# Attention heads in a Trainium2 GNN kernel: another order of steps, and reciprocals carried by one transpose and a DMA

## The chip, the core and the metric

The kernel runs on one core of a Trainium2 chip (trn2). Its engines work through their own queues in order and meet at semaphores: TensorE (PE; its weight loads are PEld), VectorE (DVE), ScalarE (ACT), GpSimd (POOL) and SyncE (SP), which here only issues DMAs. The metric is the device time of one execution in microseconds; lower is better.

## What is computed

Four graph layers one after the other, each added to its input and layer-normalised, on `x` of 16 batches x 512 nodes x 64 features and a sparse 512 x 512 matrix `adj`. The change is in the second layer, a graph attention of eight heads:

```python
def gat_layer(x, graph, W, b):
    h = x @ W
    s = jnp.einsum('bnd,bmd->bnm', h, h) * graph
    s = jnp.where(s == 0.0, NEG_INF, s)
    a = jax.nn.softmax(s, axis=2)
    return jnp.einsum('bnm,bmd->bnd', a, h) + b
heads = jax.vmap(lambda W, b: gat_layer(flow_x, graph, W, b))(Wh, bh)
H, B, N, D = heads.shape
cat = jnp.moveaxis(heads, 0, 2).reshape(B, N, H * D)
x = jax.nn.leaky_relu(cat, negative_slope=0.01)
out = gat_layer(x, graph, W_out, b_out)
```

The eight heads of a batch are taken two at a time. 128 (batch, head) units are so 64 pairs. A head's scores are made as (x M) x^T with M = W W^T, its output as (a x) W + b.

## The kernel before

The heads run in one loop that every engine unrolls for itself: `for g in range(HSTEPS + HTAIL)` with `i, t = divmod(g, 4)`. Step g does row tile t (128 of the 512 nodes) of pair i, for both heads; 256 steps hold scores, and HTAIL = 15 more finish what is behind. Sixteen steps are one batch. All work that belongs to a pair is spread over later steps by conditions on t and g % 16, so the order of each engine's queue is written out by hand.

In a step, in TensorE's order: six score matmuls into banks 0 and 1 (L953 to L957), after VectorE has reduced the step before (`h_mx`); at t=3 the map Z of the pair two back (L968, banks 6 and 7; it reads `pxn`); eight 128x128 transposes of the exponentials of two steps ago into banks 2 and 3 (L752, a helper that all transposes share); at t=0 the features of the next pair (L934, L935, bank 7, which will be `hr` and `hl`); at t=1 four transposes of `rcd` into bank 6; at g % 16 = 10 the sides, that is the transposes of the next batch's x (bank 6); at g % 16 = 14 the fold of finished outputs (L1002, bank 6); one part m of the weighted sum of pair ia (L1012, bank 4; m = 0 at t=2, then t=3, t=0, t=1); at t=1 G, the output product of the pair three back (L1022, bank 5).

VectorE: reduction of the scores with their maxima (L1318), at t=0 the leaky relu `lr` of Z's output (L1323), at t=2 `pxn` = weighted sum x reciprocals (L1331; the trace calls this tile z), then `ex` (L1337), at t=1 the low half of the features (L1304, `hl`) and the reciprocals of the exponentials' sums (L1347); at g % 16 = 10 the low half of the sides (L1299, `xl`).

ScalarE: copies of the transposed tiles out of PSUM (L671), at t=3 Z's output plus bias (L680), the exponentials (L691), at t=0 the high half of the features (L653, `hr`), at t=1 the copy of the spread reciprocals from bank 6 to `rcbc` (L700), and a few copies once a batch (L648 sides, L707 `gT2`, L716 `G`).

GpSimd: three small operations a step on the maxima (L458, L459, L463: `ng`, the bias of the exponentials), at t=2 `copy_reciprocals` (L436: 8 columns spread to 128x512 `rcd`), once a batch the doubled x (L428).

The reciprocals of pair j so go: VectorE (t=1 of step group j+1), GpSimd (t=2), TensorE and ScalarE (t=1 of group j+2), VectorE's `pxn` (t=2). SP has loaded all inputs by then and waits for the output.

Of the kernel before, what the change touches and what calls it, by code (L numbers as in the profile page):

```python
# [5 lines left out]
ALU = mybir.AluOpType  # L6
ACT = mybir.ActivationFunctionType
AX = mybir.AxisListType
F32 = mybir.dt.float32
# [17 lines left out]
HTAIL = 15  # L27
# [15 lines left out]
def gnn_stack_program(nc, x, adj, iv, W1, b1, W2, b2, Wh, bh, Wo, bo, W_l2, W_l3, a_l3, bias_l3, out):  # L43
    with ExitStack() as ctx:
# [99 lines left out]
        zz = hf  # L144
        pb = sb("pb", [P, 2, 2])
        pn = sb("pn", [P, 2, 2])

        with ExitStack() as heads_only:
            xd = heads_only.enter_context(nc.sbuf_tensor("xd", [P, 2, T, 2, D], F32))
            rcd = heads_only.enter_context(nc.sbuf_tensor("rcd", [P, T, 2, D], F32))  # L150
            gT2 = heads_only.enter_context(nc.sbuf_tensor("gT2", [P, N], F32))
# [68 lines left out]
        h_rcd = sem("h_rcd")  # L220
        h_rcb_pe = sem("h_rcb_pe")
# [90 lines left out]
        def _(sp):  # L312
# [24 lines left out]

            for c in range(CHUNKS):
# [8 lines left out]
        def _(pool):  # L347
# [83 lines left out]
            def copy_reciprocals(j):  # L431

                pool.wait_ge(h_rcp, j + 1)
                if j >= 1:
                    pool.wait_ge(h_rcb_pe, j)
                pool.tensor_copy(rcd[:, :, :, :], h_rc[:, j % 2, :, :].rearrange("p u t -> p t u").unsqueeze(3)  # L436
                                 .to_broadcast([P, T, 2, D])).then_inc(h_rcd, 1)

            def heads_pool():
# [13 lines left out]
                for g in range(HSTEPS + HTAIL):  # L453
# [10 lines left out]
                    if t == 2 and 0 <= i - 1 < PAIRS:  # L464
                        copy_reciprocals(i - 1)
# [22 lines left out]
        def _(act):  # L488
# [155 lines left out]
            def heads_act():  # L644
# [16 lines left out]
                for g in range(HSTEPS + HTAIL):  # L661
                    i, t = divmod(g, T)
                    if 0 <= g - 2 < HSTEPS:
# [5 lines left out]
                        for h in range(2):  # L669
                            act.wait_ge(h_T, 2 * (g - 2) + h + 1)  # L670
                            act.copy(pT_all[:, iq % 2, h, :, tq * P:(tq + 1) * P],  # L671
                                     banks[2 + h][:, :].rearrange("p (m c) -> p m c", m=T)).then_inc(h_pt, 1)
                    if t == 3 and 0 <= i - 2 < PAIRS:
# [27 lines left out]
                    if g % 16 == 10:  # L701
                        bg = (g - 26) // 16
                        if 0 <= bg < B:
                            act.wait_ge(h_G, 4 * bg + 4)
                            if bg >= 1:
                                act.wait_ge(h_gn_pe, bg)
                            act.copy(gT2[:, :], banks[5][:, :]).then_inc(h_gev, 1)  # L707
                        if g // 16 + 1 < B:
                            side_high(g // 16 + 1)
                    if g % 16 == 14:  # L710
                        bg = (g - 30) // 16
                        if 0 <= bg < B:
                            act.wait_ge(h_gn_pe, bg + 1)
                            if bg == 0:
                                act.wait_ge(s_normed, CHUNKS)
                            act.copy(G[:, bg * T * D:(bg + 1) * T * D], banks[6][:, 0:T * D]).then_inc(h_gn, 1)  # L716
# [33 lines left out]
        def _(pe):  # L750
# [170 lines left out]
            def heads_pe():  # L921
# [20 lines left out]
                for g in range(HSTEPS + HTAIL):  # L942
# [36 lines left out]
                    if t == 0 and i + 1 < PAIRS:  # L979
# [4 lines left out]
                    if t == 1 and 0 <= i - 2 < PAIRS:  # L984
                        ir = i - 2
# [422 lines left out]
```

## Time and profile before

| | |
|---|---|
| median of 3 runs | 1715.11 us (1699.75 to 1721.76) |
| profiled execution | 1721.86 us, its span 1720.1 us |
| granted TensorE clock over the span | 0.925 |
| busy: TensorE matmuls / VectorE / ScalarE / GpSimd | 1511.6 / 1216.5 / 1114.4 / 570.4 us |
| first and last reduction of the heads (L1318) | 194.0 and 1232.7 us |

```profile
PE   6999598998989989999899899899979995699992
DVE  3343777777778777777777777777645888846676
ACT  3222477777777778777777777777745673467781
POOL 1100334344444344344334344444233551411010
PEclk9999699999999999999999999999966997868885
```

Each digit is a fortieth of the span, the busy share in tenths, for PEclk the granted clock. The flat part from the fifth slice to the twenty-eighth is the loop of the heads. A busy share is an average; which wait ends last in each step has to be read from the waits and the timeline.

### The profile page before, as it was taken

How to read it: one execution, taken by the hardware profiler on the slowest of the kernel's cores; microseconds unless marked ns; L12 is line 12 of the kernel's file. 1: busy time of each engine (PE TensorE's matmuls, PEld its weight loads, DVE VectorE, ACT ScalarE, POOL GpSimd, SP SyncE). 2: the span in 40 equal slices, each digit the busy share in tenths (PEclk: the TensorE clock that was granted, in tenths of full speed). 3: DMA queues.
4: the chain of work that ended last, by engine and by line, in shares of the span. 5: the costliest groups of instructions: out<-in, count | busy, mean ns of one | idle time of the engine just before them, and what ended most of it. 6: DMA issues, size and time to landing. Idle time of an engine off the chain costs nothing.

```text
span 1720.1 us, 28535 instructions
## 1 busy us (share of the span) xinstructions
PE 1511.6 (88%) x8508; PEld 932.9 (54%) x8508; DVE 1216.5 (71%) x2906; ACT 1114.4 (65%) x2449; POOL 570.4 (33%) x1130
## 2 busy tenths in 40 slices
PE   6999598998989989999899899899979995699992
PEld 5666344444544444444444444444447774578882
DVE  3343777777778777777777777777645888846676
ACT  3222477777777778777777777777745673467781
POOL 1100334344444344344334344444233551411010
PEclk9999699999999999999999999999966997868885
DMA  8000000000000000000000000000000000000002
GB/s 147 1 1 0 1 1 1 1 1 1 1 1 1 1 1 1 1 1 1 1 1 1 1 1 1 1 1 1 1 1 1 1 1 1 1 1 1 0 2 49
DMA packets 30731, 10.09 MB, mean 6 GB/s; under 512 B 29056, under 2 KB 30080, under 8 KB 30592
## 3 DMA queue, kind: packets, MB, share of 16 engines
q1 hardware_dynamic: 28608, 7.75, 2.4%
q8 instruction: 67, 1.10, 0.3%
q10 hardware_dynamic: 1984, 0.66, 0.2%
q14 instruction: 72, 0.59, 0.1%
HBM read 6.30 MB, written 2.10 MB: 5 GB/s over the span
## 4 chain that ended last, share of the span: by engine, by line
issue 36%; POOL 24%; PE 18%; DVE 6%; ACT 2%; POOLq 0%; DVEq 0%; ACTq 0%
POOL pb L458 7%; POOL pn L459 7%; PE bank L887 7%; PE bank L752 5%; POOL ng L463 5%; POOL rcd L436 4%; PE bank L858 2%; PE bank L857 1%; DVE X L1105 1%; PE bank L866 1%; PE bank L868 1%; DVE mean L1103 1%; DVE X L1124 1%; DVE vare L1110 1%; DVE v_st_all L1131 1%
## 5 line engine op out<-in xcount | busy, mean ns | idle before, releaser
L1318 DVE CUSTOM_DVE_ANT_0 sc<-bank,A 128x512 f32<-128x512 f32 x512 | 332.9, 688 | 204.7 <-PE bank L957 204.2
L691 ACT ACTIVATE pr<-ex,ng 128x512 f32<-128x512 f32 x512 | 366.8, 722 | 134.2 <-POOL ng L463 132.4
L752 PE MATMUL bank<-ident,pr 128*128 128x128 f32 x2560 | 382.0, 290 | 3.4 <-ACT pT_all L671 1.6
L752 PEld LDWEIGHTS bank<-ident,pr 128*128 128x128 f32 x2560 | 289.8, 147 | 155.5 <-issue 98.0
L671 ACT COPY pT_all<-bank 128x512 f32<-128x512 f32 x512 | 275.1, 592 | 119.2 <-PE bank L752 119.1
L1337 DVE SCALAR_TENSOR_TENSOR ex<-sc 128x512 f32<-128x512 f32 x512 | 331.8, 690 | 0.0
L458 POOL TENSOR_SCALAR pb<-mx 128x2 f32<-128x2 f32 x256 | 131.0, 512 | 590.4 <-DVE mx L1318 589.3
L1012 PE MATMUL bank<-pT_all,xd 128*64 128x512 f32 x1024 | 278.6, 621 | 44.1 <-DVE z L1331 42.9
L953 PEld LDWEIGHTS bank<-x_st_all,hr 64*128 64x128 f32 x512 | 48.3, 185 | 213.6 <-issue 205.3
L887 PE MATMUL bank<-hb,pT_all 128*128 128x64 f32 x1024 | 156.1, 307 | 0.4 <-ACT pT_all L604 0.4
L887 PEld LDWEIGHTS bank<-hb,pT_all 128*128 128x128 f32 x1024 | 153.9, 231 | 0.7 <-ACT pT_all L604 0.6
L459 POOL TENSOR_SCALAR pn<-mx 128x2 f32<-128x2 f32 x256 | 136.9, 535 | 0.0
L953 PE MATMUL bank<-x_st_all,hr 64*128 64x512 f32 x512 | 129.3, 501 | 5.7 <-DVE mx L1318 4.2
L390 POOL TENSOR_SCALAR ng<-mx 128x1 f32<-128x1 f32 x128 | 52.7, 412 | 236.6 <-DVE mx L1229 210.2
L604 ACT COPY pT_all<-bank 128x512 f32<-128x512 f32 x128 | 75.0, 586 | 58.3 <-PE bank L752 58.2
L1012 PEld LDWEIGHTS bank<-pT_all,xd 128*64 128x64 f32 x1024 | 52.4, 135 | 102.0 <-ACT pT_all L671 53.9
L463 POOL TENSOR_TENSOR ng<-pb,pn 128x2 f32<-128x2 f32 x256 | 96.0, 375 | 21.3
L955 PE MATMUL bank<-x_st_all,hl 64*128 64x512 f32 x512 | 102.1, 395 | 0.0
L957 PE MATMUL bank<-x_st_all,hr 64*128 64x512 f32 x512 | 101.9, 394 | 0.0
L968 PE MATMUL bank<-z,v_st_all 64*128 64x512 f32 x256 | 68.8, 611 | 37.1 <-DVE x_st_all L1299 29.9
L691 ACT ACTIVATION_READ_ACCUMULATOR pr<-ex,ng 128x1 f32 x512 | 99.4, 194 | 0.0
L1323 DVE SCALAR_TENSOR_TENSOR hf<-hf 128x512 f32<-128x512 f32 x128 | 82.5, 687 | 6.5 <-ACT hf L680 6.5
(168 smaller groups left out, 2274.8 us busy)
## 6 DMA issues: line engine op xcount, KB each, us to landing
G<-in_x_dram SPq DMA_DIRECT2D x4, 512.0 KB, 9.3
X<-in_x_dram SPq DMA_DIRECT2D x4, 512.0 KB, 6.8
out_dram<-X SPq DMA_DIRECT2D x16, 128.0 KB, 2.2
A<-in_adj_dram SPq DMA_DIRECT2D x4, 256.0 KB, 4.5
v_st_all<-in_L_gnn_Wh_dram ACTq DMA_DIRECT2D x4, 128.0 KB, 5.9
wo_all<-in_L_gnn_W_out_dram SPq DMA_DIRECT2D x1, 256.0 KB, 2.9
ex<-in_L_gnn_W_dram ACTq DMA_DIRECT2D x4, 32.0 KB, 7.5
bh_col<-in_L_gnn_bh_dram SPq DMA_DIRECT2D x8, 0.5 KB, 2.1
```

Of the source, the lines that this page charges most:

```text
L458: pool.tensor_scalar(pb[:, f, :], mx2[:, f, :], 0.0, GROW, ALU.is_equal, ALU.mult).then_inc(h_pb, 1)
L459: pool.tensor_scalar(pn[:, f, :], mx2[:, f, :], -GROW, None, ALU.mult).then_inc(h_pb, 1)
L463: pool.tensor_tensor(ng2[:, f, :], pb[:, f, :], pn[:, f, :], ALU.add).then_inc(h_ng, 1)
L671: act.copy(pT_all[:, iq % 2, h, :, tq * P:(tq + 1) * P], banks[2 + h][:, :].rearrange("p (m c) -> p m c", m=T)).then_inc(h_pt, 1)
L691: act.activation(pr[:, 2 * f + h, :], ex[:, 2 * f + h, :], ACT.Exp, bias=ng2[:, f, h:h + 1], scale=-GROW, accum_out=h_ls[:, i % 2, h, t:t ...
L752: return pe.transpose(to, of, ident[0:parts, 0:parts])
L887: mm = pe.matmul(banks[6 + slot][:, part * D:(part + 1) * D], pT[:, slot, m, part * P:(part + 1) * P], hb[:, slot, m, 0:D], start=(m == 0) ...
L953: pe.matmul(banks[h][:, :], hr[side[h], par, tile], xh[bp][side[h], :], start=True, stop=False)
L955: pe.matmul(banks[h][:, :], hl[side[h], par, tile], xh[bp][side[h], :], start=False, stop=False)
L1012: mm = pe.matmul(banks[4][h * D:(h + 1) * D, :], xd[:, ia // 4 % 2, m, 0, :], pT_all[:, ia % 2, h, m, :], start=(m == 0), stop=(m == T - 1))
L1318: dve.tensor_tensor_reduce(sc[:, 2 * f + h, :], banks[h][:, :], A[:, t, :], 1.0, LOWEST, ALU.mult, ALU.max, mx2[:, f, h:h + 1]).then_inc(h ...
L1337: dve.scalar_tensor_tensor(out=ex[:, 2 * f + h, :], in0=sc[:, 2 * f + h, :], scalar=0.0, in1=sc[:, 2 * f + h, :], op0=ALU.is_equal, op1=AL ...
```

## The change

- The weighted sum (L1012) starts a step later: m = 0 at t=3, m = 1 and 2 together at t=0, m = 3 at t=1, none at t=2.
- Reciprocals: VectorE makes them at t=0 instead of t=1. At t=1 of the same group TensorE transposes `h_rc` (128 x 8) once, into 8 rows of bank 6; at the start of t=2 ScalarE copies these to `rrow`; SP writes `rrow` to `rc_rows` in DRAM, waits for it and for the previous pair's `pxn`, and reads each of the two rows back, spread to 64 partitions of `rcbc`. The GpSimd copy, the four transposes and ScalarE's copy to `rcbc` go.
- Features (TensorE and ScalarE) at t=1 instead of t=0; their low half on VectorE at t=2, ahead of `ex`, instead of t=1 behind it. `pxn` is issued ahead of it.
- G (L1022) at t=2 instead of t=1.
- Sides at g % 16 = 8 (t=0) instead of 10; their low half at 9, ahead of `ex`. The transpose of the reciprocals at 9 waits for it; Z no longer does.
- `gT2` is copied at 11, ahead of Z's output, the fold and the copy to G are at 12; HTAIL is 13.

```diff
@@ -24,7 +24,7 @@
 LOWEST = -3.0e38
 PAIRS = B * HEADS // 2
 HSTEPS = PAIRS * T
-HTAIL = 15
+HTAIL = 13
...
+            for j in range(PAIRS):
+                sp.wait_ge(h_rrow, j + 1)
+                sp.dma_start(rc_rows[j % 4].rearrange("u (t p) -> (u t) p", p=P),
+                             rrow[:, j % 2, :]).then_inc(h_row, 16)
+                sp.wait_ge(h_row, 16 * (j + 1))
+                if j >= 1:
+                    sp.wait_ge(h_pxn, j)
+                for h in range(2):
+                    sp.dma_start(rcbc[h * D:(h + 1) * D, :], rc_rows[j % 4, h, :].partition_broadcast(D))\
+                      .then_inc(h_rcbc, 16)
+
...
-                    if t == 2 and 0 <= i - 1 < PAIRS:
-                        copy_reciprocals(i - 1)
...
+                    if t == 2 and 0 <= i - 1 < PAIRS:
+                        act.wait_ge(h_rct, i)
+                        if i - 1 >= 2:
+                            act.wait_ge(h_row, 16 * (i - 2))
+                        act.copy(rrow[:, (i - 1) % 2, :], banks[6][0:2 * T, 0:P]).then_inc(h_rrow, 1)
...
-                    if t == 0 and i + 1 < PAIRS:
+                    if t == 1 and i + 1 < PAIRS:
                         features_high(i + 1)
-                    if t == 1 and 0 <= i - 2 < PAIRS:
-                        act.wait_ge(h_rcb_pe, i - 1)
-                        if i - 2 >= 1:
-                            act.wait_ge(h_pxn, i - 2)
-                        act.copy(rcbc, banks[6][:, :]).then_inc(h_rcbc, 1)
...
+                    if g % 16 == 8 and g // 16 + 1 < B:
+                        side_high(g // 16 + 1)
+                    if g % 16 == 12 and 0 <= (g - 28) // 16 < B:
...
                         pe.wait_ge(h_pxn, iz + 1)
-                        pe.wait_ge(h_al, min(iz + 3, PAIRS))
-                        pe.wait_ge(h_xl, min((g + 5) // 16 + 1, B))
-                        if (g - 31) // 16 >= 0:
-                            pe.wait_ge(h_gn, min((g - 31) // 16 + 1, B))
+                        pe.wait_ge(h_al, min(i + 2, PAIRS))
+                        pe.wait_ge(h_rrow, min(i, PAIRS))
...
-                    if t == 0 and i + 1 < PAIRS:
+                    if t == 1 and i + 1 < PAIRS:
                         if i >= 3:
                             pe.wait_ge(h_z, 2 * (i - 2))
                         pe.wait_ge(h_al, i + 1)
                         features(i + 1)
-                    if t == 1 and 0 <= i - 2 < PAIRS:
-                        ir = i - 2
-                        pe.wait_ge(h_rcd, ir + 1)
-                        if ir >= 1:
-                            pe.wait_ge(h_z, 2 * ir)
-                        for tt in range(T):
-                            mm = transpose(banks[6][:, tt * P:(tt + 1) * P],
-                                           rcd[:, tt, :, :].rearrange("p u d -> p (u d)"))
-                        mm.then_inc(h_rcb_pe, 1)
-                    if g % 16 == 10 and g // 16 + 1 < B:
-                        if i - 2 >= 0:
-                            pe.wait_ge(h_rcbc, i - 1)
+                    if g % 16 == 8 and g // 16 + 1 < B:
+                        if i >= 3:
+                            pe.wait_ge(h_z, 2 * (i - 2))
                         sides(g // 16 + 1)
-                    if g % 16 == 14 and 0 <= (g - 30) // 16 < B:
-                        bg = (g - 30) // 16
+                    if t == 1 and 0 <= i - 1 < PAIRS:
+                        pe.wait_ge(h_rcp, i)
+                        if i - 1 >= 2:
+                            pe.wait_ge(h_z, 2 * (i - 2))
+                        if g % 16 == 9 and g // 16 + 1 < B:
+                            pe.wait_ge(h_xl, g // 16 + 2)
+                        if g % 16 == 13 and (g - 28) // 16 >= 0:
+                            pe.wait_ge(h_gn, min((g - 28) // 16 + 1, B))
+                        transpose(banks[6][0:2 * T, 0:P], h_rc[:, (i - 1) % 2, :, :].rearrange("p u t -> p (u t)"))\
...
-                    if 0 <= g - 6 < HSTEPS:
-                        ia, m = divmod(g - 6, T)
-                        if m == 0:
+                    ia = (g - 7) // T
+                    parts = {3: (0,), 0: (1, 2), 1: (3,), 2: ()}[t]
+                    if 0 <= ia < PAIRS and parts:
+                        if t == 3:
                             pe.wait_ge(h_pt, 8 * ia + 8)
                             if ia >= 1:
                                 pe.wait_ge(h_pxn, ia)
-                        for h in range(2):
-                            mm = pe.matmul(banks[4][h * D:(h + 1) * D, :], xd[:, ia // 4 % 2, m, 0, :],
-                                           pT_all[:, ia % 2, h, m, :], start=(m == 0), stop=(m == T - 1))
-                        if m == T - 1:
+                        for m in parts:
+                            for h in range(2):
+                                mm = pe.matmul(banks[4][h * D:(h + 1) * D, :], xd[:, ia // 4 % 2, m, 0, :],
+                                               pT_all[:, ia % 2, h, m, :], start=(m == 0), stop=(m == T - 1))
+                        if t == 1:
                             mm.then_inc(h_av, 1)
-                    if t == 1 and 0 <= i - 3 < PAIRS:
+                    if t == 2 and 0 <= i - 3 < PAIRS:
...
+                    if t == 2 and 0 <= i - 2 < PAIRS:
+                        ip = i - 2
+                        dve.wait_ge(h_av, ip + 1)
+                        dve.wait_ge(h_rcbc, 32 * (ip + 1))
+                        if ip >= 1:
+                            dve.wait_ge(h_Z, 2 * ip)
+                        dve.tensor_tensor(pxn[:, :], banks[4][:, :], rcbc, ALU.mult).then_inc(h_pxn, 1)
...
+                    if t == 2 and i + 1 < PAIRS:
+                        features_low(i + 1)
+                    if g % 16 == 9 and g // 16 + 1 < B:
+                        side_low(g // 16 + 1)
...
-                    if t == 1 and i + 1 <= PAIRS:
-                        if i + 1 < PAIRS:
-                            features_low(i + 1)
-                    if t == 1 and 0 <= i - 1 < PAIRS:
+                    if t == 0 and 0 <= i - 1 < PAIRS:
                         dve.wait_ge(h_E, 8 * i)
                         if i - 3 >= 0:
-                            dve.wait_ge(h_rcd, i - 2)
+                            dve.wait_ge(h_rct, i - 2)
```

## Rows read from the trace of the kernel before

**Rows 1.** Windows view, the stretch of the heads; columns as its header names them.
```profile
core 0: us, PE busy (x) PEld busy (x) DVE busy (x) ACT busy (x) POOL busy (x), PEclk, DMA share, GB/s
190.00:1240.00 1050.00, 955.64 (x5640) 504.44 (x5638) 807.55 (x1865) 790.12 (x1836) 431.25 (x850) 0.99 0.00 1
```

**Rows 2.** Waits view, 200 to 1250 us: total, times, longest.
```profile
DVE sc L1318 <- PE bank L957: 202.2, 173, 3.7
...
PE bank L1012 <- DVE z L1331: 42.9, 46, 1.3
...
PE bank L968 <- DVE x_st_all L1299: 29.9, 15, 2.0
...
PE bank L968 <- ACT G L716: 7.2, 15, 0.6
```

**Rows 3.** Timeline, ScalarE; start us, us, engine line op tiles [idle before <-releaser].
```profile
600.88 0.73 ACT L691 ACTIVATE pr<-ex,ng 128x512 f32<-128x512 f32 x1 [1.07 <-POOL ng L463]
...
602.31 0.57 ACT L653 CAST hr<-bank 128x512 fp32r<-128x512 f32 x1
602.77 1.07 ACT L671 COPY pT_all<-bank 128x512 f32<-128x512 f32 x2
...
616.45 0.73 ACT L691 ACTIVATE pr<-ex,ng 128x512 f32<-128x512 f32 x1 [1.07 <-POOL ng L463]
```

**Rows 4.** Timeline, TensorE's matmuls, from t=3 to t=1 of a pair.
```profile
608.27 0.50 PE L953 MATMUL bank<-x_st_all,hr 64*128 64x512 f32 x2
...
609.07 1.02 PE L968 MATMUL bank<-z,v_st_all 64*128 64x512 f32 x4
610.02 1.09 PE L752 MATMUL bank<-ident,pr 128*128 128x128 f32 x8
611.04 1.08 PE L1012 MATMUL bank<-pT_all,xd 128*64 128x512 f32 x4
612.05 0.50 PE L953 MATMUL bank<-x_st_all,hr 64*128 64x512 f32 x2
...
612.94 1.09 PE L752 MATMUL bank<-ident,pr 128*128 128x128 f32 x8
613.79 0.48 PE L934 MATMUL bank<-x_st_all,m_st 128*128 128x512 f32 x1
...
614.44 1.08 PE L1012 MATMUL bank<-pT_all,xd 128*64 128x512 f32 x4
615.45 0.49 PE L953 MATMUL bank<-x_st_all,hr 64*128 64x512 f32 x2
...
617.26 0.60 PE L752 MATMUL bank<-ident,rcd 128*128 128x128 f32 x4
617.79 1.08 PE L1012 MATMUL bank<-pT_all,xd 128*64 128x512 f32 x4
618.70 1.03 PE L1022 MATMUL bank<-hf,wo_all 128*64 128x512 f32 x4
619.66 0.50 PE L953 MATMUL bank<-x_st_all,hr 64*128 64x512 f32 x2
```

**Rows 5.** Groups by line, the transposes of the reciprocals.
```profile
L752 PE MATMUL bank<-ident,rcd 128*128 128x128 f32 x256 | 38.5, 273 | 0.0
```

**Rows 6.** Timeline, VectorE, one step t=0.
```profile
613.15 0.69 DVE L1318 CUSTOM_DVE_ANT_0 sc<-bank,A 128x512 f32<-128x512 f32 x1 [1.26 <-PE bank L957]
...
614.38 1.29 DVE L1323 SCALAR_TENSOR_TENSOR hf<-hf 128x512 f32<-128x512 f32 x2
615.59 1.29 DVE L1337 SCALAR_TENSOR_TENSOR ex<-sc 128x512 f32<-128x512 f32 x2
616.79 0.69 DVE L1318 CUSTOM_DVE_ANT_0 sc<-bank,A 128x512 f32<-128x512 f32 x1
```

**Rows 7.** DMA issues: line engine op xcount, KB each, median us to landing.
```profile
G<-in_x_dram SPq DMA_DIRECT2D x4, 512.0 KB, 9.3
...
out_dram<-X SPq DMA_DIRECT2D x16, 128.0 KB, 2.2
...
bo_bc<-in_L_gnn_b_out_dram SPq DMA_DIRECT2D x1, 32.0 KB, 3.6
```

More of the change, by code:

```diff
@@ L144, in gnn_stack_program @@
         zz = hf
+        rc_rows = nc.dram_tensor("rc_rows", [4, 2, N], F32)
         pb = sb("pb", [P, 2, 2])
@@ L149, in gnn_stack_program @@
             xd = heads_only.enter_context(nc.sbuf_tensor("xd", [P, 2, T, 2, D], F32))
-            rcd = heads_only.enter_context(nc.sbuf_tensor("rcd", [P, T, 2, D], F32))
+            rrow = heads_only.enter_context(nc.sbuf_tensor("rrow", [2 * T, 2, P], F32))
             gT2 = heads_only.enter_context(nc.sbuf_tensor("gT2", [P, N], F32))
@@ L219, in gnn_stack_program @@
         h_rcp = sem("h_rcp")
-        h_rcd = sem("h_rcd")
-        h_rcb_pe = sem("h_rcb_pe")
+        h_rct = sem("h_rct")
+        h_rrow = sem("h_rrow")
+        h_row = sem("h_row")
         h_rcbc = sem("h_rcbc")
@@ L429, in stage_batch @@
                                  .to_broadcast([P, T, 2, D])).then_inc(h_xd, 1)
[L431 to L437, printed above, removed]
             def heads_pool():
@@ L672, in heads_act @@
                                      banks[2 + h][:, :].rearrange("p (m c) -> p m c", m=T)).then_inc(h_pt, 1)
+                    if g % 16 == 11 and 0 <= (g - 27) // 16 < B:
+                        bg = (g - 27) // 16
+                        act.wait_ge(h_G, 4 * bg + 4)
+                        if bg >= 1:
+                            act.wait_ge(h_gn_pe, bg)
+                        act.copy(gT2[:, :], banks[5][:, :]).then_inc(h_gev, 1)
                     if t == 3 and 0 <= i - 2 < PAIRS:
@@ L693, in heads_act @@
                                            accum_out=h_ls[:, i % 2, h, t:t + 1]).then_inc(h_E, 1)
-                    if t == 0 and i + 1 < PAIRS:
+                    if t == 1 and i + 1 < PAIRS:
                         features_high(i + 1)
-                    if t == 1 and 0 <= i - 2 < PAIRS:
-                        act.wait_ge(h_rcb_pe, i - 1)
-                        if i - 2 >= 1:
-                            act.wait_ge(h_pxn, i - 2)
-                        act.copy(rcbc, banks[6][:, :]).then_inc(h_rcbc, 1)
[L701 to L710, printed above, removed]
-                        bg = (g - 30) // 16
[L712 to L716, printed above, removed]
+                    if g % 16 == 8 and g // 16 + 1 < B:
+                        side_high(g // 16 + 1)
+                    if g % 16 == 12 and 0 <= (g - 28) // 16 < B:
+                        bg = (g - 28) // 16
+                        act.wait_ge(h_gn_pe, bg + 1)
+                        if bg == 0:
+                            act.wait_ge(s_normed, CHUNKS)
+                        act.copy(G[:, bg * T * D:(bg + 1) * T * D], banks[6][:, 0:T * D]).then_inc(h_gn, 1)
             square(0, 2)
@@ L1324, in heads_dve @@
                                                      op0=ALU.mult, op1=ALU.max).then_inc(h_lr, 1)
-                    if t == 2 and 0 <= i - 2 < PAIRS:
-                        ip = i - 2
-                        dve.wait_ge(h_av, ip + 1)
-                        dve.wait_ge(h_rcbc, ip + 1)
-                        if ip >= 1:
-                            dve.wait_ge(h_Z, 2 * ip)
-                        dve.tensor_tensor(pxn[:, :], banks[4][:, :], rcbc, ALU.mult).then_inc(h_pxn, 1)
+                    if t == 2 and i + 1 < PAIRS:
+                        features_low(i + 1)
+                    if g % 16 == 9 and g // 16 + 1 < B:
+                        side_low(g // 16 + 1)
                     if g < HSTEPS:
```

8 lines of the change are left out of this document (4 added, 4 removed).

## Prediction

> **What bounds the kernel now.** I read the busy table by slices first, to see which stage the diff touches: the pair loop of the heads fills the span from about 194 to 1240 us, and the other stages (the first propagation, the outer attention, the last two layers) run none of the changed code. The windows view of that stretch comes next [rows 1]: TensorE is busy for 955.6 of 1050 us at a granted clock of 0.99 (its upper level, 2.4 GHz), VectorE for 807.6, ScalarE for 790.1, GpSimd for 431.3. So only 94 us of the stretch are free on TensorE, and the reader should ask who holds those. The waits view answers [rows 2]: 42.9 us are the weighted sum (L1012) waiting for `pxn` (the product at L1331, which the trace calls z), 46 times, up to 1.3 us; 29.9 us are the map matmul Z (L968) waiting for the low half of the sides, 15 times 2 us; 7.2 us are Z waiting for the copy of G. In the other direction VectorE waits 202.2 us for the score matmuls (L957). So TensorE is the bound, VectorE has slack, and a wait of TensorE or an instruction less on TensorE shortens the kernel, while work on GpSimd or ScalarE is free as long as it isn't late. The chain of waits names GpSimd's three small operations and "issue"; it follows the engine that answers last, and I don't take it as the bound, since VectorE and GpSimd idle before each of their turns.
>
> **One pair before, in detail.** Two exponentials one pair apart (600.88 and 616.45, [rows 3]) give a period of 15.57 us for four steps. In TensorE's order of time [rows 4] I take starts, since ends are modelled. From start to start: scores to Z 0.80, Z to transposes 0.95, transposes to weighted sum 1.02, weighted sum to scores 1.01: step t=3 is 3.78. Scores to transposes 0.89, transposes to features 0.85, features to weighted sum 0.65, to the next scores 1.01: t=0 is 3.39 (rounded sums are 0.01 apart). t=1 runs from 615.45 to 619.66, 4.21, of which the four reciprocal transposes hold 0.53, weighted sum to G 0.91, G to scores 0.96; transposes to the next group is then 617.26 - 615.45 - 0.89 = 0.92. The rest of the period, 4.19, is t=2: 0.89 + 1.02 + 1.01 = 2.92 of work and 1.2 of waiting for `pxn`.
>
> **The change, part by part.**
> - *The weighted sum one step later* (m=0 at t=3, m=1 and 2 at t=0, m=3 at t=1, none at t=2). Its matmuls stay the same in number. What goes is the wait at t=2, where TensorE stood for a `pxn` that VectorE made in that same step. At t=3 `pxn` has been waited for by Z anyway. -42.9 us.
> - *Reciprocals.* Four 128x128 transposes a pair become one of an 8-column tile. No row shows that form; bounds are a quarter of the four, 0.13 us, and all of their 0.53 us. It is one instruction with fewer columns, so 0.13: -0.40 x 64 = -25.6 us [rows 4, 5]. ScalarE's copy of 128x512, 0.57 us like that of hr [rows 3], becomes one of 8x128 and GpSimd's expansion goes: nothing on TensorE, both engines have slack [rows 1].
> - *The row of reciprocals through DRAM.* It is hidden if it lands before the next pair's `pxn`; priced below.
> - *Features to t=1, G to t=2.* Same instructions. The new order gives, with the spacings above: t=0 0.89 + 1.02 + 0.91 + 1.01 = 3.83 (the second weighted sum at 0.91, as the G that follows one); t=1 0.89 + 0.85 + 0.65 + 0.13 + 1.01 = 3.53; t=2 0.89 + 0.92 + 0.96 = 2.77; t=3 3.78. Sum 13.91 us. Work before was 15.57 - 1.2 = 14.35; less 0.40 is 13.95, so the shuffle itself costs 0.
> - *Sides at t=0.* Z no longer waits, but the reciprocal transpose at t=1 now waits for the low half (xl). Priced by the same schedule: ~0.65 us instead of 2.0, so -29.9 + 9.8 = -20.1 us.
> - *The copy of G* (at step 12 of 16, consumed at 13) is queued behind the exponentials of t=0, which end at 5.83 in the schedule below, so it ends by 6.3; its reader comes at 3.83 + 0.89 + 0.85 + 0.65 = 6.2, plus the fold matmuls' own 1 us or so at t=0: -7.2 us.
> - *Tail, 13 steps for 15.* The removed steps only issued waits. The last pair now sees two DMAs in a row instead of a copy, four transposes and a copy; other work of the tail covers most of it: +2 us (0 to +4).
>
> **Does anything else hold 13.91?** A walk through one pair, 0 being the start of its first scores. VectorE [rows 6]: reduction starts 1.10 after the scores and takes 1.23, the `lr` pair 1.21, the `ex` pair 1.20, so 0.60 for one 128x512 operation. t=0: reduction 1.10 to 2.33, lr to 3.54, ex to 4.74, reciprocal to 4.9. t=1: scores at 3.83, reduction 4.93 to 6.16, ex to 7.36. t=2: scores at 7.36, reduction 8.46 to 9.69, pxn to 10.29, low features (hl) to 10.89, ex to 12.09. t=3: scores at 10.13, reduction only at 12.09 (VectorE is late by 0.86) to 13.32, which TensorE needs at 13.91. So VectorE, with 4 x 2.43 + 1.21 + 1.2 + 0.14 = 12.3 us a pair, still fits, with 0.6 to spare at the end. Z comes up at 10.13 + 0.80 = 10.93 and wants hl (10.89 plus a hand-over): zero slack, the tightest place. ScalarE [rows 3, 6]: an exponential pair starts at latest 2.07 after its reduction (614.38 to 616.45) and takes 1.43; a 128x512 copy 0.46 (602.31 to 602.77). At t=1: 6.16 + 2.07 = 8.23, to 9.66, high features (hr) to 10.12, needed by VectorE at 10.29: slack 0.2. `rrow` is copied by 10.4; Z wants it at 10.93. For the sides: exponentials of t=0 end at 4.40 + 1.43 = 5.83, high half 6.3; VectorE's reduction of t=1, 0.53 later, ends 6.69, low half 7.3; TensorE comes to the reciprocal transpose at 4.36 + 0.89 + 0.85 + 0.65 = 6.75: 0.65 of waiting with the hand-over.
> New waits at Z: bounds 0 and 0.3 us a pair (half a VectorE operation by which hl may miss its place; more is rival 1); I take 0.1, nearer to the zero that the walk gives: +6 us.
>
> **The DMAs.** `rrow` is ready at about 10.4, `pxn` needs `rcbc` at 13.91 + 9.69 = 23.6: 13.2 us for a 4 KB write, its completion and two reads of 128 KB. The nearest rows: 2.2 us for 128 KB from SBUF to DRAM, 3.6 for a row broadcast to 128 partitions [rows 7]. Write 2.2, reads 3.6 each even if one after the other, 9.4 us in all: hidden, 3.8 to spare. SP has nothing else queued until the output.
> By the Trainium skill (page "DMA: Bandwidth & Descriptors", section "Anatomy of one DMA — SWDGE (gpsimd) path") a DMA has a fixed cost of about 2.0 us plus its bytes at 436 GB/s, and a receipt from HBM is the slowest; as an estimate the chain would be 2.0 + 2.3 + 2.3 = 6.6 us. The 2.2 us row agrees; by either number the chain is hidden and the sum is the same.
>
> **Sum.** -42.9 - 25.6 - 20.1 - 7.2 + 6 + 2 = -88 us. The profiled span is 1720.1, the execution 1721.9; the median of the three runs is 1715.1, 7 below it. 1715 - 88 = **1627 us**. Bounds: the transpose at 0.53 (+26), new waits at 0.3 (+13), tail (+2): 1668. No new wait and none for the sides (-16): 1611, and the runs shown spread by 15 below the median: 1600.
>
> **Rivals.**
> 1. *The slack is not there* (0.20). VectorE at t=2 does reduction, pxn, hl, ex in a row before it can reduce t=3, and hl waits for ScalarE's hr behind the exponentials of t=1. If the pair comes 0.7 us late (my 0.2 and 0 of slack, and VectorE's lateness of 0.86, would not hold), 0.6 x 64 = 38 us are given back: about 1665, 1650 to 1690. For: VectorE would be at 88%. Against: before, VectorE waited 202.2 / 64 = 3.2 us a pair for scores [rows 2].
> 2. *The stand moves instead of going* (0.09): each step becomes the longer of TensorE's and VectorE's part plus the hand-over, as scores wait for the last reduction and the reduction for the scores; the pair stays above 15 us. About 1700, no change to be measured. Against: the walk shows VectorE recovering at t=1 and t=3.
> 3. *The DMA chain is the bound, slower* (0.07). `pxn` sits in VectorE's order before hl, ex and the next reduction; if `rcbc` is late everything stops. Period = chain + about 0.7. It costs more than it saves from a chain of about 14.9 us; at 18 us the pair is 18.7, + 3.1 x 64 = about +200, 1915. For: large loads landed after 9.3 us in the table of issues [rows 7]. Against: these had 512 KB each, four together.
> 4. Forecast (0.64), its own range 1605 to 1650.
>
> Of rival 1, 0.05 lies above 1681. Faster by over 2% (about what a measurement of this kernel can tell from no change): 0.64 + 0.15 = 0.79. Within 2%: 0.05 + 0.09 = 0.14, slower 0.07. The range 1600 to 1685 leaves out rivals 2 and 3.
>
> **What would show it.** Right: in the waits of the changed kernel L1012 <- pxn is gone, Z <- xl is gone with a smaller one at the reciprocal transpose; the period of an undisturbed pair is 13.9 to 14.2; TensorE's idle time in the heads is under 30 us; `rcbc` lands within 10 us of `rrow`. Wrong: Z waiting for hl, or scores for a reduction, by over 0.3 us in most pairs (rival 1 or 2); VectorE's pxn waiting for a DMA (rival 3); the one transpose taking as long as the four; a granted clock below 0.9 in the heads.

## The result and the profile after

The changed kernel takes 1594.48 us in the median of 4 runs (1592.21 to 1621.13), the kernel before 1718.43 (1699.75 to 1724.53): a ratio of 0.9291, 95% interval 0.9199 to 0.9384, so 7.1% faster. The profiled execution after has a span of 1591.1 us, 129.0 less than before. The forecast was 1627 us; the direction was right and the gain was 124 us where 88 were forecast, outside the range's lower end of 1600.

Single executions of one kernel differ by up to 46 us (70 in `a_fill2`) at another granted clock, between profiled executions of the same kernel nearly all of it in stretches that the change doesn't touch; the ratios leave the disturbed ones out, and causes are read here from the stretch of the heads, which repeats to 0.2 us. Cut at the first and last score reduction of each attention (first and last start that the one line's view gives), the two spans compare so:

| stretch | before, us (clock) | after, us (clock) | difference |
|---|---|---|---|
| to the first reduction of the heads | 194.0 (0.93) | 194.2 (0.93) | +0.2 |
| heads, first to last reduction | 1038.7 (0.99) | 928.9 (0.99) | -109.8 |
| tail of the heads, to the outer attention's first reduction | 30.4 (0.84) | 28.3 (0.81) | -2.1 |
| outer attention | 157.3 (0.85) | 140.6 (0.95) | -16.7 |
| third layer | 94.4 (0.81) | 95.1 (0.80) | +0.7 |
| last layer's attention | 160.6 (0.79) | 166.3 (0.75) | +5.7 |
| last normalisation and output | 44.7 (0.50) | 37.7 (0.64) | -7.0 |

First the windows view over the heads as the table cuts them: the kernel before, the changed kernel, and one pair of the changed kernel without sides or fold (an undisturbed pair). [rows 1] has a slightly wider stretch of the kernel before.

```profile
core 0: us, PE busy (x) PEld busy (x) DVE busy (x) ACT busy (x) POOL busy (x), PEclk, DMA share, GB/s
194.00:1232.70 1038.70, 946.72 (x5594) 499.86 (x5596) 803.45 (x1858) 782.14 (x1819) 427.79 (x846) 0.99 0.00 1
...
194.20:1123.10 928.90, 911.35 (x5408) 472.74 (x5408) 801.69 (x1856) 755.84 (x1819) 331.26 (x783) 0.99 0.06 19
...
599.89:613.99 14.10, 14.10 (x85) 7.13 (x83) 12.43 (x30) 11.58 (x29) 5.10 (x13) 1.00 0.09 21
```

TensorE, free for 92 us before, is free for 18 now, and for nothing at all within this pair. VectorE does the same work in 110 us less; ScalarE is busy for 26 us less and GpSimd for 97, as their copies of the reciprocals are gone. The waits view, from 190 to 1125 us, answers to [rows 2]:

```profile
DVE sc L1320 <- PE bank L958: 126.3, 156, 1.9
...
PE bank L753 <- DVE x_st_all L1301: 10.7, 15, 0.7
...
PEld bank L967 <- DVE z L1328: 0.7, 1, 0.7
```

The 42.9 us of the weighted sum on `pxn`, the 29.9 us of Z on the sides and the 7.2 us on G are gone. The one large wait left on TensorE is the transpose of the reciprocals for the low half of the sides, 15 times 0.7 us. VectorE still waits for scores, 126 us for 202. TensorE's matmuls over one pair, scores to scores, answer to [rows 4]:

```profile
599.89 0.50 PE L954 MATMUL bank<-x_st_all,hr 64*128 64x512 f32 x2
...
600.79 1.09 PE L753 MATMUL bank<-ident,pr 128*128 128x128 f32 x8
601.81 1.94 PE L1014 MATMUL bank<-pT_all,xd 128*64 128x512 f32 x8
603.67 0.50 PE L954 MATMUL bank<-x_st_all,hr 64*128 64x512 f32 x2
...
604.57 1.09 PE L753 MATMUL bank<-ident,pr 128*128 128x128 f32 x8
605.42 0.48 PE L935 MATMUL bank<-x_st_all,m_st 128*128 128x512 f32 x1
...
605.97 0.27 PE L753 MATMUL bank<-ident,h_rc 128*8 128x128 f32 x1
606.17 1.08 PE L1014 MATMUL bank<-pT_all,xd 128*64 128x512 f32 x4
607.18 0.50 PE L954 MATMUL bank<-x_st_all,hr 64*128 64x512 f32 x2
...
608.08 1.09 PE L753 MATMUL bank<-ident,pr 128*128 128x128 f32 x8
609.10 1.08 PE L1024 MATMUL bank<-hf,wo_all 128*64 128x512 f32 x4
610.11 0.50 PE L954 MATMUL bank<-x_st_all,hr 64*128 64x512 f32 x2
...
610.91 1.12 PE L967 MATMUL bank<-z,v_st_all 64*128 64x512 f32 x4
611.96 1.09 PE L753 MATMUL bank<-ident,pr 128*128 128x128 f32 x8
612.98 1.08 PE L1014 MATMUL bank<-pT_all,xd 128*64 128x512 f32 x4
613.99 0.50 PE L954 MATMUL bank<-x_st_all,hr 64*128 64x512 f32 x2
```

From scores to scores the four steps take 3.78, 3.51, 2.93 and 3.88 us, 14.10 in all; the walk had 3.83, 3.53, 2.77 and 3.78, 13.91. The two longer steps are G after the transposes (1.02 and 1.01 for 0.92 and 0.96) and Z to the transposes (1.05 for 0.95). The tightest place, on VectorE's timeline (it answers to [rows 6]):

```profile
608.29 0.69 DVE L1320 CUSTOM_DVE_ANT_0 sc<-bank,A 128x512 f32<-128x512 f32 x1 [0.99 <-PE bank L958]
...
609.51 0.69 DVE L1328 TENSOR_TENSOR z<-bank,hb 128x512 f32<-128x512 f32 x1
610.12 0.68 DVE L1306 TENSOR_TENSOR hl<-bank,hr 128x512 fp32r<-128x512 f32 x1
610.72 1.28 DVE L1343 SCALAR_TENSOR_TENSOR ex<-sc 128x512 f32<-128x512 f32 x2
611.92 0.69 DVE L1320 CUSTOM_DVE_ANT_0 sc<-bank,A 128x512 f32<-128x512 f32 x1
```

`hl` gives way to `ex` at 610.72 and Z starts at 610.91: ready just in time. The reduction of t=3 starts 1.81 us after its scores, where 1.10 is the least: VectorE is late there by 0.7 (0.86 in the walk) and has caught up by the next step.

Starts of the reciprocals on VectorE, one a pair, give the periods. They repeat through the whole loop:

| pair | before | after | difference |
|---|---|---|---|
| undisturbed (two of four) | 15.57 | 14.10 | -1.47 |
| with the sides | 17.87 (19.5 three times) | 15.42 | -2.45 |
| with the fold | 16.34 | 14.95 | -1.39 |
| four pairs, one batch | 65.35 | 58.57 | -6.78 |

### The profile page after: what moved, and what is told of

It is laid out like the page before. It is cut to its first block, busy times and chain, and to the rows that moved or that the text cites. A ratio compares the mean times of both kernels' runs of the same rounds, so it can differ in the third digit from the quotient of the medians.

```text
span 1591.1 us, 28218 instructions
## 1 busy us (share of the span) xinstructions
PE 1459.0 (92%) x8316; PEld 891.1 (56%) x8316; DVE 1215.7 (76%) x2906; ACT 1086.5 (68%) x2449; POOL 473.9 (30%) x1066
## 4 chain that ended last, share of the span: by engine, by line
PE 74%; DVE 8%; ACT 2%; issue 2%; POOL 0%; DVEq 0%; POOLq 0%; ACTq 0%
PE bank L753 22%; PE bank L1014 16%; PE bank L888 7%; PE bank L954 7%; PE bank L1024 4%; PE bank L967 4%; PE bank L958 4%; PE bank L956 4%; PE bank L859 2%; PE bank L867 1%; PE bank L869 1%; DVE sc L1320 1%; PE bank L858 1%; DVE X L1107 1%; PE bank L1002 1%
## 5 line engine op out<-in xcount | busy, mean ns | idle before, releaser
L753 PE MATMUL bank<-ident,pr 128*128 128x128 f32 x2560 | 375.6, 287 | 1.8 <-ACT pT_all L679 0.8
L753 PEld LDWEIGHTS bank<-ident,pr 128*128 128x128 f32 x2560 | 285.0, 145 | 154.7 <-issue 133.3
L463 POOL TENSOR_SCALAR pb<-mx 128x2 f32<-128x2 f32 x256 | 124.8, 487 | 577.2 <-DVE mx L1320 575.5
L679 ACT COPY pT_all<-bank 128x512 f32<-128x512 f32 x512 | 271.1, 581 | 4.6 <-PE bank L753 3.1
L1014 PE MATMUL bank<-pT_all,xd 128*64 128x512 f32 x1024 | 261.6, 611 | 0.0
L888 PE MATMUL bank<-hb,pT_all 128*128 128x64 f32 x1024 | 144.5, 292 | 0.0
L888 PEld LDWEIGHTS bank<-hb,pT_all 128*128 128x128 f32 x1024 | 142.0, 215 | 0.0
L464 POOL TENSOR_SCALAR pn<-mx 128x2 f32<-128x2 f32 x256 | 129.9, 507 | 0.0
L607 ACT COPY pT_all<-bank 128x512 f32<-128x512 f32 x128 | 74.9, 585 | 44.1 <-PE bank L753 43.9
L694 ACT ACTIVATE hf<-bank,bh_col 128x512 f32<-128x512 f32 x128 | 81.5, 694 | 6.6 <-PE bank L967 6.6
L468 POOL TENSOR_TENSOR ng<-pb,pn 128x2 f32<-128x2 f32 x256 | 75.7, 296 | 21.3
```

What stands on the lines that cost most here:

```text
L463: pool.tensor_scalar(pb[:, f, :], mx2[:, f, :], 0.0, GROW, ALU.is_equal, ALU.mult).then_inc(h_pb, 1)
L464: pool.tensor_scalar(pn[:, f, :], mx2[:, f, :], -GROW, None, ALU.mult).then_inc(h_pb, 1)
L679: act.copy(pT_all[:, iq % 2, h, :, tq * P:(tq + 1) * P], banks[2 + h][:, :].rearrange("p (m c) -> p m c", m=T)).then_inc(h_pt, 1)
L753: return pe.transpose(to, of, ident[0:parts, 0:parts])
L888: mm = pe.matmul(banks[6 + slot][:, part * D:(part + 1) * D], pT[:, slot, m, part * P:(part + 1) * P], hb[:, slot, m, 0:D], start=(m == 0) ...
L1014: mm = pe.matmul(banks[4][h * D:(h + 1) * D, :], xd[:, ia // 4 % 2, m, 0, :], pT_all[:, ia % 2, h, m, :], start=(m == 0), stop=(m == T - 1))
```

## Experiments

All are the changed kernel with one edit, but for `b_av` (an edit of the kernel before), the unaltered `a_ctl` and `a_ctl2`, and `a_fill` and `a_fill2` (two edits). "Heads" is the time from the first to the last reduction of the profiled execution.

### Does the gain outside the heads repeat?

The changed kernel, unaltered.

> The changed kernel once more, unaltered. Two theories of the 19 us by which the time fell more than the heads' loop did (129 us in the span against 110 from first to last score reduction): (chance) the granted clock in the outer attention differs from execution to execution, so its 141 us from first to last reduction will come out anywhere from 140 to 158 here; (effect) the change itself brings the clock up earlier, so it is 139 to 143 again. The heads, 928.9 us from first to last reduction, should repeat within 1 us under both.

Heads 929.0 us; outer attention 160.5 us at a clock of 0.82. Timed ratio 0.9231 (0.9151 to 0.9311). So the loop repeats, and the outer attention of one and the same kernel takes 140.6 us once and 160.5 another time: over all profiled executions of kernels that differ only ahead of it, it takes from 140.6 to 211 us, and its duration goes with the clock. The medians alone leave a doubt, since they differ by 124, 133 and (`a_ctl2`) 127 us, where heads and tail explain 112. Executions at the same mean granted clock over the span remove most of it. On the chip of `a_ctl2`, the kernel before and the changed one took 1700.11 and 1587.21 us at 0.937, 1712.59 and 1597.73 at 0.929, 1730.17 and 1613.89 at 0.919: 113, 115 and 116 us. So nearly all of the 16.7 us is the clock of that execution and not the change's.

### The weighted sum alone, in the kernel before

```diff
-                    if 0 <= g - 6 < HSTEPS:
-                        ia, m = divmod(g - 6, T)
+                    ia = (g - 7) // T
+                    parts = {3: (0,), 0: (1, 2), 1: (3,), 2: ()}[t]
...
```

> The kernel before with the weighted sum alone moved one step later (m=0 at t=3, 1 and 2 at t=0, 3 at t=1). Theory: only the stall on pxn goes, 1.25 us start to start in each undisturbed pair, which becomes 14.3 us long; in the pair with the sides and in that with the fold there is less work between VectorE's or ScalarE's answer and Z, so 1 us is lost again in each: heads about 40 us shorter than 1038.7. Rival (all stalls of TensorE on pxn are worth only the 42.9 us of the waits view, spread over all pairs): undisturbed pair 14.4 to 14.6. Rival (the move alone brings it all): 100 us.

Slower: 1746.98 us, ratio 1.0136 (1.0052 to 1.0221), heads 1086.5 for 1038.7. The undisturbed pair falls to 14.74 (0.83 less, not 1.25: with nothing but scores and transposes at t=2, TensorE now waits 0.48 us for the reduction). But the pair with the sides takes 20.2 to 21.7 us, and the one with the fold 17.2 to 20.2. TensorE's timeline at Z of a pair with the sides, and at Z of the next, with the fold, shows why:

```profile
645.49 2.08 PE L968 MATMUL bank<-z,v_st_all 64*128 64x512 f32 x4 [3.73 <-DVE x_st_all L1301]
647.50 1.97 PE L752 MATMUL bank<-ident,pr 128*128 128x128 f32 x8
649.40 1.98 PE L1014 MATMUL bank<-pT_all,xd 128*64 128x512 f32 x4
651.30 0.75 PE L953 MATMUL bank<-x_st_all,hr 64*128 64x512 f32 x2
...
665.65 2.08 PE L968 MATMUL bank<-z,v_st_all 64*128 64x512 f32 x4 [1.72 <-ACT G L716]
```

and the windows view of the stretch behind the first wait and of the one after it:

```profile
645.50:651.30 5.80, 5.80 (x16) 2.36 (x16) 2.15 (x6) 2.38 (x5) 1.40 (x3) 0.50 0.00 0
652.00:656.00 4.00, 4.00 (x26) 1.89 (x24) 3.35 (x8) 1.79 (x5) 1.69 (x3) 1.00 0.02 4
```

With no weighted sum to cover it, Z waits 3.7 us for the sides instead of 2.0, and 1.7 us for the copy of G instead of 0.5. Behind the longer wait the granted clock is 0.50, the lower of its two levels (1.2 GHz), for about 6 us: eight transposes take 1.90 us from start to start for 1.02, the weighted sum 1.90 for 1.01. The stall costs itself and then up to 3 us more. The low level came behind all 15 waits for the sides (3.0 to 3.7 us) and behind 9 of the 15 waits of 1.7 us for G. The kernel before has the same, more rarely. Its timeline at one of its three pairs of 19.5 us:

```profile
494.50 1.13 PE L968 MATMUL bank<-z,v_st_all 64*128 64x512 f32 x4 [2.02 <-DVE x_st_all L1299]
495.56 1.91 PE L752 MATMUL bank<-ident,pr 128*128 128x128 f32 x8
497.39 1.90 PE L1012 MATMUL bank<-pT_all,xd 128*64 128x512 f32 x4
499.22 0.50 PE L953 MATMUL bank<-x_st_all,hr 64*128 64x512 f32 x2
```

The wait is the same 2.0 us as in the other batches, but here the transposes and the weighted sum ran at the lower level and 1.6 us were lost. After the change no wait of TensorE in the steady loop is over 0.71 us and no such pair is left. The Trainium skill (page "TensorE: Matmul & The Clock Gate", section "Part 1: The HAM clock gate (the "warmup" mystery)") says of the clock gate that its share of pulses is set by how busy the array has been recently. The traces agree in so far as the low clock in the heads stands behind waits (3.7 us in `b_av`), though not behind each of them (2.0 us, 3 of 15).

### Only the weighted sum's place undone

```diff
-                    ia = (g - 7) // T
-                    parts = {3: (0,), 0: (1, 2), 1: (3,), 2: ()}[t]
+                    if 0 <= g - 6 < HSTEPS:
+                        ia, m = divmod(g - 6, T)
...
```

> The changed kernel with the weighted sum at its old steps (m=0 at t=2). Theory: G now stands at t=2 between the transposes and the weighted sum and covers the pxn stall nearly whole (TensorE comes to the weighted sum 2.8 us after the scores, pxn is ready after 3.0), so the undisturbed pair is 14.1 to 14.4 us and the heads 0 to 20 us longer than 928.9. Rival (moving the weighted sum is what removes the stall): the 1.25 us return, pair 15.3, heads +70 us.

1679.62 us, ratio 0.9746; heads 1014.1, +85; undisturbed pair 15.25. The rival had the number. The expectation overlooked that in the code G stands behind the weighted sum within a step, so it covered nothing. TensorE's timeline:

```profile
612.08 1.08 PE L1012 MATMUL bank<-pT_all,xd 128*64 128x512 f32 x4 [1.18 <-DVE z L1326]
612.96 1.06 PE L1022 MATMUL bank<-hf,wo_all 128*64 128x512 f32 x4
```

It is the old stall, 1.18 us in every undisturbed pair. So with G where the code has it the move is necessary, though by itself it made the kernel before slower. Whether G ahead of the weighted sum at t=2 would cover the stall without the move, as the expectation had it, no run shows.

### Only G's place undone

```diff
-                    if t == 2 and 0 <= i - 3 < PAIRS:
+                    if t == 1 and 0 <= i - 3 < PAIRS:
                         ig = i - 3
```

> The changed kernel with G back at t=1, so t=2 holds only scores and transposes. Theory: TensorE then comes to the scores of t=3 after 1.9 us, before the reduction is done (2.4), and to Z before hl is written (3.6 against 3.2), so about 0.9 us a pair is lost: pair 15.0, heads +55 us. Rival (places of equal work don't matter while TensorE is the bound): pair 14.1, heads +0.

1650.55 us, ratio 0.9577 (0.9483 to 0.9671); heads 981.0, +52; undisturbed pair 14.95. As the theory had it, in place and size:

```profile
617.47 0.50 PE L954 MATMUL bank<-x_st_all,hr 64*128 64x512 f32 x2 [0.49 <-DVE mx L1320]
...
618.72 1.13 PE L967 MATMUL bank<-z,v_st_all 64*128 64x512 f32 x4 [0.28 <-issue]
```

0.49 us for the reduction ahead of the scores of t=3, and Z 1.25 us after them instead of 0.80. G is as long at t=1 as at t=2; at t=2 it covers the time in which VectorE makes `pxn` and `hl`.

### The low half of the features behind ex

```diff
-                    if t == 2 and i + 1 < PAIRS:
-                        features_low(i + 1)
...
+                    if t == 2 and i + 1 < PAIRS:
+                        features_low(i + 1)
```

> The changed kernel with the low half of the features (hl) behind ex at t=2 instead of ahead of it. Theory (Z at t=3 waits for hl, with no slack, as the walk through the pair has it): hl comes 1.2 us later and TensorE stands at Z, the pair grows from 14.10 to about 15.2, heads from 929 to about 1000 us, and a wait of Z for hl shows. Rival (the place on VectorE doesn't matter, TensorE is the bound): pair 14.1.

1660.16 us in the profiled execution and 1689.48 in the other; heads 1001.1, +72; undisturbed pair 15.30. Scores to Z grow from 0.80 to 2.00 us:

```profile
608.79 0.50 PE L954 MATMUL bank<-x_st_all,hr 64*128 64x512 f32 x2
...
610.79 1.13 PE L967 MATMUL bank<-z,v_st_all 64*128 64x512 f32 x4 [1.03 <-issue]
```

The view puts this wait down to "issue" and doesn't name `hl`, as the expectation had hoped; that it is `hl` follows from the edit and the size. The 1.20 us is `ex`'s own time on VectorE, with nothing to take it up: the slack at Z is zero, as the walk said.

### Three more transposes

```diff
+                        for tt in range(1, T):
+                            transpose(banks[6][:, tt * P:(tt + 1) * P], ident[:, :])
                         transpose(banks[6][0:2 * T, 0:P], h_rc...)
```

> The changed kernel with three more 128x128 transposes (of the identity, into the unused part of bank 6) ahead of the one of the reciprocals. It prices the removed ones. Theory: 0.11 to 0.13 us each, 0.33 to 0.40 a pair, heads +21 to +26 us, since TensorE is the bound all through. Rival (the loop has slack elsewhere, the removal was worth nothing): +0.

1613.63 us, ratio 0.9433 (0.9316 to 0.9549); heads 950.0, +21.1; undisturbed pair 14.43, so 0.33 us for three, 0.11 each. The removed ones were worth 21 us, where 25.6 had been forecast. Undoing the weighted sum's place, G's place and `hl`'s place costs 85, 52 and 72 us, together nearly twice what the whole change brought: each keeps the others' gain from being lost, and such prices don't add up.

### How much the chain of DMAs may take

```diff
                 sp.wait_ge(h_row, 16 * (j + 1))
+                for extra in range(3):
+                    sp.dma_start(hop_rows[extra % 2]..., rc_rows[j % 4]...).then_inc(h_hop, 16)
+                    sp.wait_ge(h_hop, 16 * (3 * j + extra + 1))
```

`a_hop8` has 8 where `a_hop3` has 3.

> The changed kernel with three more DMAs of 4 KB, DRAM to DRAM, each awaited, between the write of the reciprocals and their reading back (the output doesn't use them). Theory (the chain of DMAs takes 4.8 us of 13.8 that it has, and is hidden): each hop adds 1.5 to 2 us, the chain is still hidden, heads 929 us. Rival (DMA latency reaches the loop): over 929 by more than 5.

> The same with eight hops. Theory: the chain of 4.8 + 8 x 1.8 = 19 us no longer fits; pxn waits for it and the period of a pair becomes the chain plus about 0.7, so 18 to 21 us for 14.1, heads +250 to +450 us. Rival (something else hides it too): 929.

SP's timeline of the changed kernel, and the row of the reads in the table of DMA issues (KB each, median us to landing):

```profile
609.87 0.27 SPq L342 DMA_DIRECT2D rc_rows<-rrow  x1
611.08 1.08 SPq L348 DMA_DIRECT2D hb<-rc_rows  x2
...
hb<-rc_rows SPq DMA_DIRECT2D x128, 128.0 KB, 2.9
```

The write at 609.87, the first read at 611.08, the second by 611.7, landed 2.9 us later: 4.8 us, against 9.4 forecast and 13.7 available (`pxn` comes at 623.61). Three hops, about 1.8 us each by SP's timeline and so some 10.3 us of chain: heads 928.9, nothing lost. Eight: 1918.85 us, ratio 1.1143 (1.0937 to 1.135), heads 1213.6, pairs of 16.2 to 23.2 us, and VectorE stands ahead of `pxn`:

```profile
712.91 0.69 DVE L1334 TENSOR_TENSOR z<-bank,hb 128x512 f32<-128x512 f32 x1 [2.95 <-issue]
```

SP's timeline of that stretch, from one write to the next:

```profile
710.70 0.48 SPq L344 DMA_DIRECT2D rc_rows<-rrow  x1
712.86 13.85 SPq L348 DMA_DIRECT2D hop_rows<-rc_rows  x8
728.10 1.10 SPq L354 DMA_DIRECT2D hb<-rc_rows  x2
729.25 0.47 SPq L344 DMA_DIRECT2D rc_rows<-rrow  x1
```

SP's own round is 18.6 us here, and the mean pair 19.1. So the slower rival's mechanism is real: what sets the period is how long SP's queue is held by one pair. Its price was right too: it gave +200 us over the kernel before for a chain of 18 us, and the heads are 175 us longer than before (285 longer than after the change). It begins somewhere between three and eight hops, too far off to matter in the changed kernel.

### The last wait: the reciprocals' transpose behind the weighted sum

`a_r_late` moves the block with the transpose of `h_rc` and its waits behind the weighted sum at t=1 in every pair, `a_r_side` only where the sides are:

```diff
-                    if t == 1 and 0 <= i - 1 < PAIRS:
+                    if t == 1 and 0 <= i - 1 < PAIRS and not (g % 16 == 9 and g // 16 + 1 < B):
                         pe.wait_ge(h_rcp, i)
...
+                    if t == 1 and 0 <= i - 1 < PAIRS and g % 16 == 9 and g // 16 + 1 < B:
+                        pe.wait_ge(h_rcp, i)
...
```

> The changed kernel with the transpose of the reciprocals behind the weighted sum at t=1, a us later, so that its wait for the low half of the sides is covered. Theory: the pair with the sides falls from 15.42 by 0.7 to 0.9 us, the others stay within 0.1; heads from 929 to about 916 us (6 either way). Rival (the wait only moves to Z at t=3, or rrow comes late): no change.

> The changed kernel with the transpose of the reciprocals behind the weighted sum only in the one pair of four that has the sides. Theory (the wait for the low half of the sides, 0.7 to 0.9 us, is covered there, and elsewhere the transpose keeps its cheaper place): that pair 14.6 us for 15.4, the others 14.10 and 14.95, heads 917 us, 12 less than the changed kernel; and 1 to 2 us less in the outer attention or none. Rival: no change.

`a_r_late`: heads 922.0; the pair with the sides falls from 15.42 to 14.63, all others rise by 0.10, the price of another neighbour for the transpose. `a_r_side`: 14.63 there and 14.10 and 14.96 elsewhere, heads 917.3, 11.6 less than the changed kernel. Timed alone it can't be told from it with certainty: 1596.51 us in the median of four from 1573.63 to 1615.29.

### The clock behind the heads

```diff
+                    if g in FILL:
+                        pe.wait_ge(h_mx, 2 * HSTEPS)
+                        for _ in range(FILL[g]):
+                            transpose(banks[0][:, 0:P], ident[:, :])
```

FILL is {264: 20, 267: 8}, and 16 more stand ahead of the outer attention.

> The kernel of a_r_side with 44 spare transposes of the identity on TensorE where it idles in the tail of the heads (20 behind the last Z, 8 behind the last G, 16 ahead of the outer attention); their result is not used. Theory (the outer attention's 141 or 157 to 174 us hang on the granted clock, which falls while TensorE idles in the tail and comes back late): the tail runs at a clock above 0.95 for 0.8, the outer attention takes 141 us in every execution, and the timed runs spread by under 10 us for 38. Rival (the clock there is not brought about by idling): as without, some executions 16 to 20 us longer.

> The changed kernel with the 44 spare transposes in the tail and nothing else. Theory (idling in the tail brings the low clock about): timed runs spread by under 12 us and their median lies 5 to 15 us under that of the changed kernel; heads 929. Rival (the narrow spread seen before was luck of four executions): the same spread as the changed kernel.

> The spare transposes and the reciprocals' transpose behind the weighted sum in the pair with the sides. Theory: 11 to 12 us under the one with the spare transposes alone, all of it in the heads, 917 us. Rival: the two gains overlap.

> The changed kernel again, on the same chip as the two below. Theory (the outer attention takes 141 us or 157 to 174 by chance of the clock): heads 929 us, timed runs spread over 25 to 40 us.

`a_fill` (with the edit of `a_r_side`): the tail at a clock of 0.96, the outer attention 140.8 us, four runs within 9.4 us (1573.96 to 1583.4). That looked like the cause. Further executions took it back. `a_fillonly`: 1591.25 to 1626.93, its median 1609.48 above the 1597.73 of the unaltered kernel beside it. `a_fill2`, the same code as `a_fill`: 1573.48 to 1589.68 in five runs, and its profiled execution 1643.17, in which the tail ran at the upper level and the outer attention nevertheless at half. The windows view of that execution, tail and start of the outer attention:

```profile
1112.00:1140.00 28.00, 24.62 (x135) 13.03 (x134) 7.52 (x14) 12.15 (x25) 4.10 (x8) 0.95 0.05 17
1140.00:1200.00 60.00, 58.89 (x206) 43.96 (x205) 28.95 (x90) 27.45 (x46) 21.31 (x44) 0.50 0.00 1
```

The opposite case is the changed kernel's own profile: tail at 0.81, outer attention at 0.95. So TensorE's idling in the tail is not what sets the clock of the outer attention, and the theory falls. What does set it stays open. `a_fill2` against `a_ctl2` on one chip: 0.9224 (0.9145 to 0.9302) and 0.9298 (0.9213 to 0.9384) of the kernel before. The intervals overlap; the 11.7 us in the heads (917.1 for 928.8) repeat, the rest isn't shown. The version to keep, by its heads, is `a_r_side`.

## Where the forecast was right, and where it was wrong

- **The bound.** Right. TensorE's idle time in the heads went from 92 to 18 us, and the busy share within a pair is full; a third of a microsecond more on TensorE per pair came out as 21 us (`a_4tr`).
- **The walk through one pair.** Right to 0.2 us: 13.91 for 14.10, and 0 us of slack at Z, shown by `a_hl_behind` and `a_g_back`. The miss of 0.19 is work whose spacing depends on its neighbours: G and Z cost 0.26 more in the new order, so "the shuffle itself costs 0" was wrong, by 12 us against the walk (0.19 x 64) or by 5 against the old work less the transposes (14.10 - 14.35 + 0.33 = 0.08 a pair).
- **The sum: this is the step that failed.** "-42.9", "-29.9" and "-7.2" are totals of the waits view, which counts idle time from the modelled end of the last matmul. From start to start, by which the walk was made, each such stall is longer: 1.25 for the recorded 1.18 at `pxn`, 2.18 for 2.02 and 0.63 for 0.47 at Z. In t=2 of the pair with the sides another 0.8 us stood (0.42 of it in the 42.9), and in t=2 of the pair with the fold 0.4, whose total I had left out. A batch of 65.35 us has four times 14.35 of work, 0.4 for the sides and 0.9 for the fold: 6.7 us were stalls, 100 us over fifteen batches, where the three terms have 80. The walk itself gave 15.57 - 13.91 = 1.66 us for an undisturbed pair; the sum used 42.9 / 64 + 0.40 = 1.07. Measured: 1.47, and 1.39 and 2.45 for the others. Had the sum been taken as the difference of the two walks, 1.66 x 64 = 106 us, it would have come near the 109.8 of the heads, but in part by luck: 1.66 is too much for an undisturbed pair and too little for one with the sides.
- **The reciprocals.** Four transposes for one: -21 us measured, -25.6 forecast. The transpose of 8 columns costs 0.1 us (0.23 + 0.20 around it, for 0.33 without).
- **Sides.** Forecast: 0.65 us of waiting left; 0.79 measured, the difference of `a_r_side`.
- **New waits at Z, +6:** none came. **Tail, +2:** -2.1.
- **What was not undone alone:** the place of the features on TensorE, that of the sides and the fold, and the copies that left ScalarE and GpSimd. Their part is read from the timelines and from what the sum below leaves.
- **What the text didn't have:** behind a wait of 2 us or more TensorE can come back at the lower clock level. In the kernel before that was 3 x 1.6 = 5 us in the heads. `b_av` shows it behind 1.7 us too.
- **The rest of the miss** isn't a step of the change. The 17 us of the outer attention are the clock, 0.85 in the one profiled execution and 0.95 in the other, and that the runs after caught the better side is luck. Neither part alone would have left the range: 1715 less the 112 us of heads and tail is 1603, and the forecast of 1627 less 17 is 1610. A range built on one profile should have been wider below, since the runs shown already spread by 22 us.
- **Rivals.** 1 and 2 (slack lost, stall moved) didn't come; `b_av` shows the second one with only a part of the change made: the stall on `pxn` gone, that on the sides grown. 3 (the DMA chain) needs a chain about three times as long as the 4.8 us measured. From the Trainium skill (page "DMA: Bandwidth & Descriptors", section "Anatomy of one DMA — SWDGE (gpsimd) path") the prediction had estimated 6.6 us; the section's figures are for DMAs issued from GpSimd, and these are issued by SyncE. The trace differs: the write was behind the semaphore after 1.2 us and not 2.0, each broadcast landed after 2.9 and not 2.3, and the two broadcasts ran 0.6 us apart and not one after the other.

Sum of the heads: stalls removed 100, clock falls 5, transposes 21; given back: 12 at the sides, about 5 by the order. 126 - 17 = 109, for the measured 109.8. Against the forecast of 88: stalls 20 more, clock falls 5 more, transposes 5 less, sides 2 less, order 5 where new waits had 6, tail 4 better, in all 23 of the 24 us by which heads and tail (111.9) exceed it.

## What to carry to other kernels

Price a reordering by writing the bounding engine's starts down twice, before and after, and take the difference of the two periods; totals of a waits view are too small and leave out the places where several small waits stand. An operation that is off the path still has a best place: put the bounding engine's independent work (here G) in the step in which another engine makes what it needs next, and judge the moves together, since one of them alone can lose. A DMA round trip through DRAM is a cheap way to spread a row over partitions, if its consumer is most of a period away (13.7 us here, of which some 10.3 were still hidden in `a_hop3`).

## What the runs showed of the hardware

- Behind a wait of 3.7 us TensorE ran at the lower clock level for about 6 us, transposes and matmuls taking 1.9 times as long (`b_av`). The low level came behind all 15 waits of 3.0 to 3.7 us and 9 of 15 of 1.7 us in `b_av`, behind 3 of 15 of 1.7 to 2.0 us in the kernel before, and behind none of at most 1.4 us in the loop of `a_av_back`. The length of the wait alone doesn't decide it: in `a_hop8` one of 3.5 us was not followed by it and one of 2.0 was.
- The outer attention, unchanged code, took for example 140.6, 157.3, 160.5 or 211.1 us, at granted clocks of 0.95, 0.85, 0.82 and 0.60, with TensorE busy for over 97% of it; keeping TensorE busy ahead of it didn't prevent that.
- 4 KB written to DRAM was acknowledged 1.2 us after its issue (2.2 in the median of `a_hop8`, where the write often followed two broadcasts at once), a DRAM-to-DRAM copy of 4 KB took about 1.8 us, a 2 KB row spread to 64 partitions landed after 2.9.
- One 128x128 transpose more in a row of them costs 0.11 us, while [rows 5] give 273 ns as the duration of one.
